# Tiles placed at multiples of 512 bytes, two raw rotary tiles, and a last expert batch finished by token chunk

**Trace summary.** How to read it: one execution, slowest core, us unless ns; L and a number is a source line. 1 busy time by engine, 2 the same in 40 slices (tenths; PEclk the granted TensorE clock), 3 DMA queues, 4 the chain that set the end, 5 groups by cost and what they waited for, 6 DMA issues and landing times. The chain is left out here.

```text
span 1925.6 us, 29419 instructions
## 1 busy us (share of the span) xinstructions
PE 1825.1 (95%) x10664; PEld 1418.1 (74%) x10664; DVE 922.9 (48%) x1581; ACT 627.2 (33%) x1088; POOL 705.7 (37%) x525
## 2 busy tenths in 40 slices
PE   6899999999999999999999997999999999999996
PEld 4577676777767677677777776888888888888884
DVE  4565656556565665656433683242424232333321
ACT  4333333333333333333223112333333333333331
POOL 1232223223221222322100033565757575757563
PEclk9999999999999999999999998999999999999998
DMA  7000101010010100102033115033304230422011
GB/s 259 23 1 17 51 6 62 1 42 26 17 51 6 62 1 29 39 17 61 17 120 110 50 66 191 22 71 106 85 0 109 87 65 0 131 87 44 6 16 22
DMA packets 68588, 104.81 MB, mean 54 GB/s; under 512 B 12304, under 2 KB 29456, under 8 KB 68496
## 3 DMA queue, kind: packets, MB, share of 16 engines
q1 hardware_dynamic: 53568, 76.92, 12.2%
q0 software_dynamic: 7200, 16.78, 4.9%
q10 hardware_dynamic: 7728, 9.71, 1.4%
HBM read 78.23 MB, written 25.17 MB: 54 GB/s over the span
## 5 line engine op out<-in xcount | busy, mean ns | idle before, releaser
L1861 DVE CAST hh<-hid 128x512 fp32r<-128x512 f32 x128 | 92.6, 723 | 453.3 <-ACT hid L1806 453.3
L1731 POOL TENSOR_TENSOR w1l<-w_raw,w1h 128x512 fp32r<-128x512 f32 x112 | 185.3, 1654 | 153.4 <-ACT w1h L1798 153.3
L441 POOL TENSOR_TENSOR prob<-prob,rinv 128x512 f32<-128x512 f32 x64 | 66.7, 1043 | 460.1 <-DVE rinv L700 460.1
L95 PE MATMUL bank_o<-Mh,mix_h 128*128 128x512 f32 x512 | 211.6, 413 | 2.3 <-DVE mix_l L671 1.4
L95 PE MATMUL e_h<-xh,w1h 128*128 (+1 forms) x512 | 203.5, 397 | 5.6 <-POOL w1l L1731 5.6
L97 PE MATMUL e_h<-xh,w1l 128*128 (+1 forms) x512 | 202.7, 396 | 0.0
L96 PE MATMUL e_h<-xl,w1h 128*128 (+1 forms) x512 | 202.7, 396 | 0.0
L97 PE MATMUL bank_o<-Mh,mix_l 128*128 128x512 f32 x512 | 202.6, 396 | 0.0
L96 PE MATMUL bank_o<-Ml,mix_h 128*128 128x512 f32 x512 | 202.2, 395 | 0.0
L95 PE MATMUL e_y<-w2h,hh 128*128 128x512 f32 x512 | 201.2, 393 | 0.0
L96 PE MATMUL e_y<-w2l,hh 128*128 128x512 f32 x512 | 200.6, 392 | 0.0
(11 more groups left out here) (303 smaller groups left out, 3486.3 us busy)
## 6 DMA issues: line engine op xcount, KB each, us to landing
w_raw<-in_W_dram SPq DMA_DIRECT2D x56, 512.0 KB, 4.2
stage<-in_x_dram SPq DMA_DIRECT2D x8, 1024.0 KB, 6.3
x_res<-in_x_dram SPq DMA_DIRECT2D x32, 256.0 KB, 3.2
out_dram<-x_res SPq DMA_DIRECT2D x32, 256.0 KB, 2.0
flat_dram<-flat_sb ACTq DMA_DIRECT2D x32, 256.0 KB, 2.0
rows<-out_dram SPq DMA_DIRECT2D x4, 1024.0 KB, 5.4
stage<-in_W_dram SPq DMA_DIRECT2D x8, 512.0 KB, 5.6
x_res<-out_dram SPq DMA_DIRECT2D x3, 1024.0 KB, 5.2
```

What stands on the lines that cost most here:

```text
L95: nc.tensor.matmul(out, ah, bh, start=start and n == 0, stop=False)
L441: nc.gpsimd.tensor_tensor(prob[:, i % 2, :, :], prob[:, i % 2, :, :], rinv[:, :].unsqueeze(2).to_broadcast([P, HB, C]), ALU.mult).then_inc ...
L1731: nc.gpsimd.tensor_tensor(w1l[:, k, :, :], w1_at(pair, chunk), w1h[:, k, :, :].bitcast(F32), ALU.subtract).then_inc(S["w1_lo"], 1)
L1861: nc.vector.tensor_copy(hh[:, k, :], hid[:, k, :]).then_inc(S["h_hi"], 1)
```

**Old kernel.**

| | before |
|---|---|
| median of 3 runs | 1929.16 us (1926.45 to 1935.68) |
| profiled execution, its own time | 1927.72 us |
| span of its trace | 1925.6 us |
| mean granted TensorE clock | 0.985 of full speed |
| TensorE busy | 1825.1 us, 95% |
| VectorE, ScalarE, GpSimd busy | 922.9, 627.2, 705.7 us |

**Reference program.**

```python
h = x @ WA + bA
kv_lat, q_lat = jnp.split(h, 2, axis=-1)
kRt = _rope(h @ WB + bB, 0)
qRt = _rope(h @ WC + bC, 0)           # xr * cos + (pairs swapped) * sin
...
scores = jnp.einsum('bhqd,bhkd->bhqk', qf, kf) * dk ** (-0.5)
attn = jax.nn.softmax(jnp.where(causal, scores, -jnp.inf), axis=-1)
out = jnp.einsum('bhqk,bhkd->bhqd', attn, v)
x = x + out @ WZ + bZ
...
for i in range(E):                    # 4 experts, capacity 1024 tokens
    sel_p, sel_idx = jax.lax.top_k(score, capacity)
    h = jax.nn.gelu(flat_x[sel_idx] @ W1[i], approximate=False)
    out = out.at[sel_idx].add((h @ W2[i]) * p)
```

**Modification.** Large tiles are placed so that each begins at a multiple of 512 bytes in a partition: small ones are gathered at the front, at the end or at a fixed place, and a pad fills what is left.

```diff
+LINE = 512
+SMALL_AT = 228672
+
+def align(nc, ctx, name):
+    short = -(-(-nc.sbuf_base // 32) * 32) % LINE
+    if short:
+        ctx.enter_context(nc.sbuf_tensor(f"pad_{name}", [1, short // 4], F32))
...
+        load_table(nc, ctx, K, "column")
+        for name, shape in (("wg", [P, TC, NE]), ("bias", [P, 5])):
+            K[name] = ctx.enter_context(nc.sbuf_tensor(name, shape, F32))
...
+        align(nc, ctx, "front")
         load_table(nc, ctx, K, "always")
...
+            at = SMALL_AT
+            for name, shape in (("fside", [NSUB, C]), ("sel", [NSUB, B]), ("bC", [P, NU]),
+                                ("rmax", [P, HB]), ("rsum", [P, HB]), ("rinv", [P, HB]), ("here", [1, 1])):
+                K[name] = nc.alloc_sbuf_tensor_at(name, shape, F32, offset=at)
...
+        align(nc, ctx, "late")
         K["rows"] = ctx.enter_context(nc.sbuf_tensor("rows", [P, CH, T], F32))
```

```diff
-        raw, swapped = sb("rope_raw", [P, GT]), sb("rope_swapped", [P, GT])
+        raw, swapped = sb("rope_raw", [P, 2, GT]), sb("rope_swapped", [P, GT])
...
             def q_raw(g, u):
                 act.wait_ge(S["qr_mm"], g * NU + u + 1)
-                act.wait_ge(S["swap_ev"], g * NR + u + 1)
-                act.wait_ge(S["cos_ev"], g * NR + u + 1)
-                nc.scalar.activation(raw[:, :], bank_p[u % 2][:, :], ACT.Identity, bias=K["bC"][:, u:u + 1]
+                if u:
+                    act.wait_ge(S["swap_ev"], g * NR + u)
+                    act.wait_ge(S["cos_ev"], g * NR + u)
+                nc.scalar.activation(raw[:, (u + 1) % 2, :], bank_p[u % 2][:, :], ACT.Identity, bias=K["bC"][:, u:u + 1]
...
# ScalarE, body of a group
                 prob_transposed(g, 0)
                 mix_hi(g, 0)
+                prob_transposed(g, 1)
                 exps(g, 2)
-                prob_transposed(g, 1)
                 mix_hi(g, 1)
+                q_raw(g, UB)
                 exps(g, 3)
-                for u in range(UB, NU):
+                for u in range(UB + 1, NU):
                     q_raw(g, u)
...
# VectorE, body of a group
-                if more:
-                    spread(g + 1, 0)
                 less_max(g, 3)
                 mix_lo(g, 1)
                 queries_rope(g, 4)
+                queries_rope(g, 5)
                 softmax_sum(g, 3)
-                queries_rope(g, 5)
                 queries_rope(g, 6)
+                queries_rope(g, 7)
                 x2_tile(g, 0)
-                queries_rope(g, 7)
                 mix_lo(g, 2)
                 if more:
-                    spread(g + 1, 1)
-                    spread(g + 1, 2)
-                    spread(g + 1, 3)
+                    for i in range(NPAIR):
+                        spread(g + 1, i)
...
# GpSimd, body of a group
-                q_cos(g, 4)
-                q_cos(g, 5)
+                for u in range(UB, NU):
+                    q_cos(g, u)
                 gated(g, 3)
                 residual_bias(g, 1)
-                q_cos(g, 6)
-                q_cos(g, 7)
```

```diff
                 kv_tokens(0)
+                front(0)
 
-            def body(g, more):
+            def front(g):
                 prob_transpose(g, 0)
...
                 prob_transpose(g, 3)
+
+            def body(g, more):
                 wz(g, 2, range(HB))
...
                     wz(g, 7, range(HB))
+                    front(g + 1)
```

```diff
+            def held(b):                                   # TensorE
+                hidden(END - 4, 0, b)
+                spend(END - 5, 1)
+                for k in range(1, HELD):
+                    hidden(END - HELD + k, k % 2, b)
+                for c in range(CH):
+                    cols = slice(c * P, (c + 1) * P)
+                    for k in range(HELD):
+                        if c == 0:
+                            pe.wait_ge(S["h_lo"], END - HELD + k + 1)
+                            pe.wait_ge(S["w2_lo"], END - HELD + k + 1)
+                        last = split_product(nc, bank_y[c][:, :], [((hh[:, k, cols], hl[:, k, cols]),
+                                                                    (w2h[:, k, :], w2l[:, k, :]))],
+                                             start=False, stop=k == HELD - 1)
+                    last.then_inc(S["y_mm"], 1)
...
-                    scatter(b, range(CH))                  # GpSimd
+                    w1_low(END - 2, 0, b, PAIRS - 1, 0)
+                    w2_low(END - 3, 1, b, PAIRS - 2, 1)
+                    w1_low(END - 1, 1, b, PAIRS - 1, 1)
+                    w2_low(END - 2, 2, b, PAIRS - 1, 0)
+                    w2_low(END - 1, 3, b, PAIRS - 1, 1)
+                    pool.wait_ge(S["index_out"], NB)
+                    for c in range(CH):
+                        pool.wait_ge(S["y_ev"], b * CH + c + 1)
+                        pool.indirect_dma_start(out_rows, bass.IndirectOffsetOnAxis(ap=tok_out[:, c:c + 1], axis=0),
+                                                y_sb[:, c, :], None, compute_op=ALU.add).then_inc(S["scattered"], 16)
```

More of the change, by code:

```diff
@@ L55 @@
 TABLES = {
-    "always": {"ident": P, "ones": P, "part": 1},
+    "always": {"ident": P, "ones": P},
+    "column": {"part": 1},
     "attend": {"mask": NU // 2 * C, "cosq": NU * C, "sinq": NU * C, "cosk": C, "sink": C},
@@ L174, in _ @@
                 sp.dma_start(K["x_res"][:, t, :], x_first[:, t, :]).then_inc(K.xres_in[t], 16)
-        SMALL = 16 * 11
+        SMALL = 16 * 12
         @block.scalar
@@ L192, in _ @@
                 act.dma_start(K["attend"][:, :], A["attend"]).then_inc(small_in, 16)
+                act.dma_start(K["column"][:, :], A["column"]).then_inc(small_in, 16)
             def transposed(i):
@@ L252, in _ @@
                                             ALU.subtract).then_inc(m_lo, 1)
-                if i == 1:
+                if i == 2:
                     dve.wait_ge(small_in, SMALL)
@@ L258, in _ @@
                     dve.wait_ge(zeroed, 2)
-                if i in (1, 2):
-                    spread_weights(nc, K, dve, 0, range((i - 1) * GB // 2, i * GB // 2))
+                    spread_weights(nc, K, dve, 0, range(GB))
             dve.wait_ge(sum_mm, 1)
@@ L342, in attention @@
         cond_l = nc.alloc_sbuf_tensor_at("cond_l", [P, TC, GT], F32R, offset=region + half_region)
-        kv32, q32 = sb("kv32", [P, GT + C]), sb("q32", [P, GT])
-        lat32 = (kv32[:, 0:GT], q32[:, :])
+        q32 = sb("q32", [P, GT])
         lat_h, lat_l = sb("lat_h", [P, 2, GT], F32R), sb("lat_l", [P, 2, GT], F32R)
@@ L347, in attention @@
         q_rope = sb("q_rope", [P, UB, GT])
-        raw, swapped = sb("rope_raw", [P, GT]), sb("rope_swapped", [P, GT])
-        lat_bias = (raw, swapped)
+        raw, swapped = sb("rope_raw", [P, 2, GT]), sb("rope_swapped", [P, GT])
+        lat_bias = (raw[:, 0, :], swapped)
         bias_sel = swapped[0:NSUB, :].rearrange("n (b d) -> n b d", b=GB)
@@ L352, in attention @@
         prob = sb("prob", [P, 2, HB, C])
-        rmax, rsum, rinv = sb("rmax", [P, HB]), sb("rsum", [P, HB]), sb("rinv", [P, HB])
-        wait_here = sb("wait_here", [1, 1])
+        rmax, rsum, rinv, wait_here = K["rmax"], K["rsum"], K["rinv"], K["here"]
         probT = sb("probT", [P, UB, P])
@@ L357, in attention @@
         mix_l = sb("mix_l", [P, 2, 2, UB, P], F32R)
+        kv32 = sb("kv32", [P, GT + C])
+        assert nc.sbuf_base <= SMALL_AT
+        lat32 = (kv32[:, 0:GT], q32[:, :])
         bank_p = [bank("bank_p0"), bank("bank_p1")]
@@ L426, in keys_cos @@
                 nc.gpsimd.tensor_tensor(k_rope[:, :].rearrange("p (b t) -> p b t", b=GB),
-                                        raw[:, :].rearrange("p (b t) -> p b t", b=GB),
+                                        raw[:, 0, :].rearrange("p (b t) -> p b t", b=GB),
                                         K.parts["cosk"].unsqueeze(1).to_broadcast([P, GB, C]),
@@ L434, in q_cos @@
                 nc.gpsimd.tensor_tensor(q_rope[:, u % UB, :].rearrange("p (b t) -> p b t", b=GB),
-                                        raw[:, :].rearrange("p (b t) -> p b t", b=GB),
+                                        raw[:, (u + 1) % 2, :].rearrange("p (b t) -> p b t", b=GB),
                                         cos.unsqueeze(1).to_broadcast([P, GB, C]), ALU.mult).then_inc(S["cos_ev"], 1)
@@ L509, in keys_raw @@
                 act.wait_ge(S["keys_mm"], g + 1)
-                nc.scalar.activation(raw[:, :], bank_p[1][:, :], ACT.Identity, bias=K["bB"][:, 0:1]
+                nc.scalar.activation(raw[:, 0, :], bank_p[1][:, :], ACT.Identity, bias=K["bB"][:, 0:1]
                                      ).then_inc(S["raw_ev"], 1)
@@ L581, in body @@
                 exps(g, 6)
+                prob_transposed(g, 5)
                 if more:
                     latent_bias(g + 1)
-                prob_transposed(g, 5)
                 mix_hi(g, 5)
@@ L638, in latent_lo, with turn @@
                                         ALU.subtract).then_inc(S["lat_lo"], 1)
-            def turn(r, sin):
```

(124 more changed lines are left out.)

**Estimate beforehand.** TensorE was taken to bound the kernel nearly everywhere, so only its gaps, pace and end could move the time. Sum: 1929 - 18 (rotations) - 5.5 (end) - 5.5 (alignment) = 1900 us, range 1870 to 1920.

**Effect.** New time over old: 0.9963, so close to no change.

The kernel takes 1923.4 us (median of 6 runs, 1921.18 to 1925.18) against 1929.87 us before (6 runs): a ratio of 0.9963, 95% interval 0.995 to 0.9977. That is 6.5 us less, where 29 us less were forecast. The trace after has a span of 1922.3 us and a mean granted clock of 0.976 (before 0.985); TensorE is busy for 1814.6 us, 10.5 us less, and stands still for 107.7 us, 7.2 us more.

The account below looks back on a forecast made before the run.

Parts of the forecast that it names:

- last batch by token chunk: At the end, three of four scatters are issued while TensorE still works; gain 6 us less perhaps 0.5, so 5.5 us.
- placement of tiles, with the moved set-up steps: Wide matmuls start 0.23 us apart, perhaps partly from how moving rows lie; between nothing and 3 ns each, 5.5 us expected.
- two raw tiles and the order of rotations: TensorE's 25.4 us of waits for the raw rotary tile: two tiles and an earlier start gain 18 us.
- loop begun elsewhere: The 8.8 us of issue in 6 waits ahead of the scores belong to the loop's turn and only move; 0 counted.
- strongest rival: TensorE waits about 3 us per group for VectorE's addition, rotations give only 10 us, tail stalls: about 1940 us; slower 0.05.
- The one stall feared there: In the chunk-wise end, held chunks wait for weights, costing perhaps 0.5 us of the 6 us gain.

**Why the prediction was wrong.**

The forecast was 1900 us (1870 to 1920) and the kernel takes 1923.4. The direction was right and the size was not. **The main cause is the new place at which TensorE's attention loop turns: it costs 28.0 us.** With the loop alone put back where it had begun, the kernel takes 1895.4 us instead of 1923.4. The other three parts together gave 34.7 us, and the loop took most of it back. Of the loop's cost over half is standing (the waits for "issue" are 17.1 us longer, 26.3 against 9.2) and the rest is mainly the clock, at its lower level for some 7 us behind each of the six turns.

The parts, each from medians of kernels that differ in that part, taken off or put on in this one order:

| part | forecast | measured | from |
|---|---|---|---|
| last batch by token chunk | -5.5 | -7.1 to -7.3 | 1930.1 or 1930.3 to 1923.0 |
| placement of tiles, with the moved set-up steps | -5.5 | -16.8 | 1923.0 to 1906.2 |
| two raw tiles and the order of rotations | -18 | -10.8 | 1906.2 to 1895.4 |
| loop begun elsewhere | 0 | +28.0 | 1895.4 to 1923.4 |

Without the loop's move the change would have come to 1895.4 us, inside the forecast range, but partly by luck: the rotations gave 7 us less than forecast and the placement 11 us more.

**The step that failed: "It moves rather than vanishes; I count 0", said of the loop's turn.** It moved, and grew. Before, a turn showed 1.3 to 1.6 us of standing in the midst of the scores, at full clock behind five of six turns. After, the turn at 582 us shows 2.89 and 1.13 us, and the granted clock is 0.57 and 0.74 over the next two stretches of 5 us. That costs some 2.9 us more: from 585.55 to 592.73 us 14 wide matmuls and the 1.13 us of standing take 7.18 us, where 14 matmuls 0.227 us apart take 3.18. Together this turn loses 5.3 us against the 1.59 us before. The rounds of the loop say the same. From a group's first matmul with the conditioning weights WAh to the next group's TensorE took (median of six rounds) 116.2 us after and 110.9 us with the loop alone put back; it was 113.1 us before, and 108.8 us with the loop begun in the middle of 24 wide matmuls; in that last kernel no turn shows in the waits, the clock stays whole and the time is 1879.4 us.

What differs between the places is the work on both sides of the turn. In the changed kernel the turn stands behind 44 short matmuls that last about 2.3 us, at the old place behind 24 wide ones and ahead of short ones, and the gap comes 1.4 us after those wide ones end (541.33 to 542.73 us); in the fastest kernel 12 wide ones stand ahead of it and 12 behind it. The gaps stand ahead of the same instruction at all six turns, in the kernel before and in the changed one. The reading is that the instructions behind a turn come late by a few us, and in portions, and that long instructions around the turn hide this where short ones don't. The Trainium skill ("Advanced Engine Details and Errata", section "Control Flow Timing") puts a compare-and-branch at about 108 ns; no row here shows a branch by itself, and the 4.4 us that a turn shows on average (26.3 us in 6 turns) are far more than it. That the place costs 28 us is shown; that late instructions are the cause is argued. Work ahead of the turn alone does not explain it, since 24 wide matmuls left 1.59 us and 12 left none, and whether it is the work behind the turn or the place of the code itself was not tried.

**The rotations.** The step was: TensorE stands 25.4 us for the one raw tile, two tiles and the earlier order give back 18 of it. The wait did go, to 1.1 us, but VectorE does three steps of about 0.7 us for each rotation, and the addition that frees the output bank now stands behind the last of them. TensorE waits 21.4 us for that addition, 17 times as before. The forecast had named such a wait as its strongest rival, with about 3 us in each of eight groups, and it came: 1.1 and 1.6 us in turn, 2.7 us a group. The main sum left it out. Put back on top of the old loop place, one raw tile with the old order costs 10.8 us, which is what two tiles give with that wait already taken off: the term was mis-sized, 18 for 10.8. The traces place it in the rounds: 112.4 us with one raw tile against 110.9 with two (medians of six), and 102.5 against 96.4 us from the first group to the second, where the clock fell twice with one tile and not with two. The kernel with two tiles has one round of 118.0 us, with a wait of 4.3 us for x_res in it, so its waits (24.7 against 28.3 us) make the gain look smaller than it is in the other rounds. A wait of 2.8 us for the transposed probabilities went as well.

**The end.** The mechanism was right, and the term a little small. Three scatters go out under the last matmuls, and the chunk-wise end put alone into the kernel before takes it from 1930.3 to 1923.0 us. The one stall feared there, a wait for weights among the held steps, is 0.30 us in the trace.

**The placement.** The step was: part of the 0.23 us between matmuls may come from where the moving rows lie, and 5.5 us as an expectation between nothing and 3 ns a matmul. It was worth 16.8 us, near the upper end, so this term was mis-sized too, and it is not the multiple of 512 that does it. Moving all expert tiles to 480 bytes past such a multiple changed nothing (1923.2 against 1923.4 us). Parting them again, the stationary w1h at 32 and the moving xh at 480, as before, cost 9.9 us and slowed that product alone (modelled durations of 394 ns against 389), while e_y, both at 32, stayed at 389. Two pads in the kernel before that gave w1h the offset of xh, and mix_h (stationary in attention's second wide product) the offset of its moving tile Mh, took 15.4 us off it, with none of these tiles at a multiple of 512. So equal offsets within 512 bytes of the stationary and the moving tile gave the fast pace in these products; multiples of 512 everywhere are one way to have them. The rule is not complete. The same two pads also sped up the product of lat_h and Ah between them (397 to 390 ns), which kept its offsets of 352 and 96; it alternates with the product of Mh and mix_h. Those two offsets lie 256 apart, so the distance that counts may be taken within 256 bytes, which was not tried by itself.

One thing the placement part also holds is a loss: the subject weights are spread in one piece at the start, and TensorE then waits 8.2 us instead of 1.6 for the first bias rows, which begin 2.2 us later. Little of it is left when the first scores start, at 82.6 us against 82.3.

**What to carry to other kernels.**

Where a loop turns is a choice with a price: try the turn in the midst of a run of long instructions on the engine that bounds the kernel, and read the "issue" rows and the granted clock just behind it before and after. When several parts of a change are timed as one, a small total can hide a good part and a bad one of nearly its size; one kernel per part showed 35 us gained and 28 lost here. Where a matmul's pace is a few ns above that of its neighbours of the same shape, compare the two operands' offsets within 512 bytes, its own and its neighbours', and try a pad on one of them.

**What the runs showed of the hardware.**

- A float32 matmul of 512 columns (three of which make a product) starts 0.227 us after the last one at the 2.4 GHz level when stationary and moving tile have equal offsets within 512 bytes, and 0.233 us after it at offsets of 32 and 480; with 480 and 96 the median modelled durations are 393 to 395 ns against 390 at equal ones. Two groups do not fit. In the kernel before, the adapted projection's WTh and xh both stand at 480 and its median is 394 ns; in the changed kernel with the tiles after attention moved by 480 bytes they stand at 480 too, and it is 390. And lat_h with Ah, at 352 and 96, went from 397 to 390 ns when its own tiles stayed and probT, mix_h and mix_l moved, the latter two read by the product that alternates with it.
- A loop's turn on TensorE shows as 4.0 to 5.1 us of standing in two pieces behind short matmuls (26.3 us in 6 turns, 4.4 on average), 1.3 to 1.6 us at the old place, in the midst of the scores, and nothing in the midst of wide ones. After the first of these the granted clock fell to the lower level for some 7 us at all six turns; at the old place, in the kernel before, it fell after one turn of six (0.76 and 0.90 in the two stretches of 5 us from 430 us on).
- A VectorE addition of 128x512 float32 took 1.41 us beside a GpSimd product and 0.69 us in the median of its 64 executions.
